# Gate and up by Strassen's block products, with h through DRAM and down as its own phase

## What was changed

Gate and up are made in blocks: two chunks of inner rows (256) by a pair of token groups (1024 tokens), both halves of the 512 features. Such a block is a 2 x 2 by 2 x 2 block product, and it is computed with seven part products (Strassen's scheme in Winograd's form) in place of eight. S1 to S4 are sums of weight blocks, T1 to T4 sums of x1 blocks; all 14 operands are split into high and low parts. VectorE adds the parts as they leave the banks. Blocks go gate, up for pair 0, then gate, up for pair 1, then the next two chunks. The operands of all 2048 tokens stay in SBUF; the weights w1 and w3 are loaded a second time, and each unit of 256 rows is built, turned and split in one of three slots. h is stored to DRAM and loaded again in a separate down phase, whose first group also has the turning and splitting of W2. The x1 blocks are all turned on TensorE from SBUF. The identity is added to the attention weight, which replaces the addition of x, and ScalarE applies the attention layer norm. The core of the diff:

```diff
...
+PARTS = ((A11, B11, 0, True), (S2, T2, 1, True), (S3, T3, 2, True), (A12, B21, 0, False),
+         (S1, T1, 3, True), (A22, T4, 2, False), (S4, B22, 3, False))
+N_PARTS = len(PARTS)
...
+            def load_unit(u):
+                sp.wait_ge(w_turned, 2 * (u - 2) + 2)
+                load_rows(raw[:, u % 2], u % 2, 2 * (u // 2), raw_loaded[u % 2])
...
+                    sp.wait_ge(down_done, TPG * (b - 1))
+                n = 4 * (b // 2) + q_of(j % 2, b % 2)
+                sp.wait_ge(h_stored[n], 16 * (j // 2 + 1))
+                src = h_dram[j * P:(j + 1) * P, b * GROUP:(b + 1) * GROUP]
...
-            def load_x1(g):
...
+            def x1_sums(kk):
+
+                b = x_raw[1]
+                pool.wait_ge(x1_act[1], 4 * kk + 2)
+                pool.tensor_tensor(b[:, T1, kk, LO, :], b[:, B12, kk, LO, :], b[:, B11, kk, LO, :], ALU.subtract).then_inc(x1_pool[1], 1)
+                pool.wait_ge(x1_act[1], 4 * kk + 3)
+                pool.wait_ge(x1_pool[1], 4 * kk + 1)
+                pool.tensor_tensor(b[:, T3, kk, LO, :], b[:, B22, kk, LO, :], b[:, B12, kk, LO, :], ALU.subtract).then_inc(x1_pool[1], 1)
+                pool.tensor_tensor(b[:, T2, kk, LO, :], b[:, B22, kk, LO, :], b[:, T1, kk, LO, :], ALU.subtract).then_inc(x1_pool[1], 1)
+                pool.wait_ge(x1_act[1], 4 * kk + 4)
+                pool.wait_ge(x1_pool[1], 4 * kk + 3)
+                pool.tensor_tensor(b[:, T4, kk, LO, :], b[:, B21, kk, LO, :], b[:, T2, kk, LO, :], ALU.subtract).then_inc(x1_pool[1], 1)
...
+            def normalise(t):
+                a = t % TPG
+                act.wait_ge(rstd_ready, 2 * t + 2)
+                act.activation(x1_rows_of(t), at_banks[t % 3][:], ACT.Identity, bias=shift[:, a:a + 1],
+                               scale=rstd[:, a:a + 1]).then_inc(normed, 1)
...
+            def w_hi_rest(u):
+                act.wait_ge(w_step, u * A_STEPS + A_S4)
+                copy(w_ops[:, u % W_SLOTS, S3:S4 + 1, HI, :], w_ops_raw[:, u % W_SLOTS, S3:S4 + 1, LO, :], w_act)
...
+            def copy_p1(k):
...
+                copy(sums[:, k % 2, P1_COPY, :], out_banks[0][:], p1_copied)
...
+            def add_identity(a):
+
+                diagonal = aw[:, a, a * P:(a + 1) * P]
+                dve.wait_ge(aw_masked, a + 1)
+                dve.tensor_tensor(diagonal, diagonal, ident[:], ALU.add).then_inc(aw_ready, 1)
...
+            def build_rows(u, chunk):
+
+                m = u % 2
+                dve.wait_ge(signed, u + 1)
+                part = raw[:, m, chunk]
+                dve.scalar_tensor_tensor(out=part[:, DIFF, :], in0=part[:, DIFF, :], scalar=scale[:, m:m + 1],
+                                         in1=part[:, BASE, :], op0=ALU.mult, op1=ALU.add).then_inc(w_built, 1)
...
+                    x0_operand(1, X0_LO11)
...
+            def w_sum(u, step):
+                r, o, n = w_ops_raw[:, u % W_SLOTS], w_ops[:, u % W_SLOTS], u * A_STEPS
+                a1 = turn_banks[2 * (u % 2) + 1]
+                if step == A_S1:
+                    dve.wait_ge(w_act, u * A_ACTS + ACT_A_COPY)
+                    dve.tensor_tensor(r[:, S1, LO, :], r[:, A21, LO, :], r[:, A22, LO, :], ALU.add).then_inc(w_step, 1)
+                if step == A_S3:
+                    dve.wait_ge(w_act, u * A_ACTS + ACT_A_HI)
+                    dve.wait_ge(w_step, n + A_S1)
+                    dve.tensor_tensor(r[:, S3, LO, :], a1[:, 0:HALF], r[:, A21, LO, :], ALU.subtract).then_inc(w_step, 1)
+                if step == A_S2:
+                    dve.tensor_tensor(r[:, S2, LO, :], r[:, S1, LO, :], a1[:, 0:HALF], ALU.subtract).then_inc(w_step, 1)
+                if step == A_S4:
+                    dve.wait_ge(w_step, n + A_S2)
+                    dve.tensor_tensor(r[:, S4, LO, :], a1[:, HALF:HID], r[:, S2, LO, :], ALU.subtract).then_inc(w_step, 1)
+                if step == A_LO:
+                    dve.tensor_tensor(o[:, A11:A12 + 1, LO, :], a1[:].rearrange("p (n c) -> p n c", n=2),
+                                      o[:, A11:A12 + 1, HI, :].bitcast(FP32), ALU.subtract).then_inc(w_step, 1)
+                if step == A_REST:
+                    dve.wait_ge(w_act, u * A_ACTS + ACT_A_REST)
+                    dve.tensor_tensor(o[:, S3:S4 + 1, LO, :], r[:, S3:S4 + 1, LO, :], o[:, S3:S4 + 1, HI, :].bitcast(FP32),
+                                      ALU.subtract).then_inc(w_step, 1)
+
+            x0_operand(1, X0_T3)
+            x0_operand(1, X0_T2)
+            x0_operand(1, X0_LO22)
+            x0_operand(1, X0_T4)
+            x0_operand(1, X0_LO21)
+            w_sum(0, A_S1)
+            w_sum(0, A_S3)
+            w_sum(0, A_S2)
+            w_sum(0, A_S4)
+            w_sum(0, A_LO)
+            x0_operand(0, X0_LOT)
+            w_sum(0, A_REST)
+            x0_operand(1, X0_LOT)
+
...
+            def add_part(k, what):
+                b, n = sums[:, k % 2], SUMS * k
+                gate = gate_or_up(k) == 0
+                to = 4 * pair_of(k)
+                if what == SUM_U2:
+                    dve.wait_ge(part_done, N_PARTS * k + DONE_P6)
+                    dve.wait_ge(p1_copied, k + 1)
+                    dve.tensor_tensor(b[:, U2_AT, :], b[:, P1_COPY, :], out_banks[1][:], ALU.add).then_inc(summed, 1)
+                if what == SUM_U3:
+                    dve.wait_ge(part_done, N_PARTS * k + DONE_P7)
+                    dve.wait_ge(summed, n + SUM_U2)
...
+                if what == SUM_C22:
+                    dve.wait_ge(part_done, N_PARTS * k + DONE_P5)
+                    dve.wait_ge(summed, n + SUM_U3)
+                    dst = h[:, to + Q22, :] if gate else b[:, U3_AT, :]
+                    dve.tensor_tensor(dst, b[:, U3_AT, :], out_banks[3][:], ALU.add).then_inc(summed, 1)
+                if what == SUM_C21:
+                    dve.wait_ge(part_done, N_PARTS * k + DONE_P4)
+                    dst = h[:, to + Q21, :] if gate else b[:, P1_COPY, :]
+                    dve.tensor_tensor(dst, b[:, U2_AT, :], out_banks[2][:], ALU.add).then_inc(summed, 1)
+                if what == SUM_C12:
+                    dve.wait_ge(part_done, N_PARTS * k + DONE_P3)
+                    dst = h[:, to + Q12, :] if gate else b[:, U2_AT, :]
+                    dve.tensor_tensor(dst, b[:, U2_AT, :], out_banks[3][:], ALU.add).then_inc(summed, 1)
...
+            def multiply(k, q):
+                b, to = sums[:, k % 2], h[:, 4 * pair_of(k) + q, :]
+                dve.wait_ge(silu_done, 4 * (k // 2) + q + 1)
+                if q == Q11:
+                    dve.wait_ge(part_done, N_PARTS * k + DONE_P2)
+                    src = out_banks[0][:]
+                else:
+                    dve.wait_ge(summed, SUMS * k + {Q22: SUM_C22, Q21: SUM_C21, Q12: SUM_C12}[q])
+                    src = b[:, {Q22: U3_AT, Q21: P1_COPY, Q12: U2_AT}[q], :]
...
+            def x1_lo(kk, blocks, after):
+
+                dve.wait_ge(x1_pool[1], 4 * kk + 4)
+                dve.wait_ge(x1_hi_done, after)
+                dve.tensor_tensor(x_ops[1][:, blocks, kk, LO, :], x_raw[1][:, blocks, kk, LO, :], x_ops[1][:, blocks, kk, HI, :].bitcast(FP32),
+                                  ALU.subtract).then_inc(x1_step[1], 1)
...
-            def turn_x1(g, c):
-
-                dve.wait_ge(x1_loaded[c], 16 * X1_LOADS * g)
-                if c >= 1:
-                    dve.wait_ge(x1_turned, (g - 1) * KC + c)
-                elif isinstance(g, int):
-                    dve.wait_ge(h_lo_done, h_chunks_in(0))
-                dve.transpose(x1_turned_to[c], x1_blocks[:, c, :]).then_inc(x1_turned, 1)
-
...
+            def turn_unit(u):
...
+                    turn(turn_banks[2 * (u % 2) + n], [raw[:, u % 2, chunk, DIFF, c * P:(c + 1) * P] for c in range(KC)], w_turned)
...
+            def claim(k, part):
+                n = N_PARTS
+                if k == 0:
+
+                    if part == 0:
+                        pe.wait_ge(normed, TILES - 2)
+                    if part == 1:
+                        pe.wait_ge(normed, TILES - 1)
+                    if part == 2:
+                        pe.wait_ge(normed, TILES)
+                elif part == 0:
+                    pe.wait_ge(silu_done if gate_or_up(k - 1) == 0 else h_done, 4 * ((k - 1) // 2) + Q11 + 1)
+                elif part == 1:
+                    pe.wait_ge(summed, SUMS * (k - 1) + SUM_U2)
+                elif part == 2:
+                    pe.wait_ge(summed, SUMS * (k - 1) + SUM_C21)
+                elif part == 4:
+                    pe.wait_ge(summed, SUMS * (k - 1) + SUM_C12)
+                if part == 3:
+                    pe.wait_ge(p1_copied, k + 1)
+                if part == 5:
+                    pe.wait_ge(summed, SUMS * k + SUM_U3)
+                if part == 6:
+                    pe.wait_ge(summed, SUMS * k + SUM_C22)
+
+            def operands(k, part):
+                p, u = pair_of(k), 2 * chunks_of(k) + gate_or_up(k)
+                if p == 0 and part == 0:
```

(208 more changed lines are left out.)

1191 lines of the change are left out of this document (663 added, 528 removed).

## The program it belongs to

```python
def _binary_diff_weight(w, base):
    d = w - base
    coeff = jnp.mean(jnp.abs(d))
    return base + coeff * jnp.sign(d)

# attention part: the mask drops 32x32 blocks of the weight
w_masked = weight * elem_mask.astype(weight.dtype)
x = _layernorm(x + jnp.einsum('bsk,nk->bsn', x, w_masked))
# FFN part
W1, W2, W3 = (_binary_diff_weight(w, m) for w, m in ((w1, mean_w1), (w2, mean_w2), (w3, mean_w3)))
gate = jnp.einsum('bsh,ih->bsi', x, W1)
up = jnp.einsum('bsh,ih->bsi', x, W3)
h = jax.nn.silu(gate) * up
x = _layernorm(x + jnp.einsum('bsi,hi->bsh', h, W2))
```

## Where the time went without the edit

| what | value |
|---|---|
| time, median of 3 runs | 558.72 us (557.55 to 558.86) |
| span of the profiled execution | 556.8 us |
| PE (TensorE) busy | 540.3 us, 97% |
| DVE (VectorE) busy | 243.7 us, 44% |
| ACT (ScalarE) busy | 158.2 us, 28% |
| POOL (GpSimd) busy | 76.6 us, 14% |
| chain that ended last | PE 87%, DVE 6%, DMA 3%, ACT 2% |
| HBM read / written | 36.70 MB / 8.39 MB |

### Profiler output for the unedited kernel

One profiled execution on the slowest core, in us unless ns is written; L12 is line 12 of the kernel. 1 busy time (PEld: TensorE's weight loads), 2 busy tenths in 40 slices (PEclk: granted clock), 3 DMA queues, 4 the chain that ended last, 5 costly groups with the idle time before them and its releaser, 6 DMA issues.

```text
span 556.8 us, 6702 instructions
## 1 busy us (share of the span) xinstructions
PE 540.3 (97%) x2486; PEld 445.0 (80%) x2486; DVE 243.7 (44%) x388; ACT 158.2 (28%) x278; POOL 76.6 (14%) x110
## 2 busy tenths in 40 slices
PE   5999989999999999999999999999999999999995
PEld 4777768788888888888888888888888888888883
DVE  5677898775555684111311452113113611111116
ACT  3333586844444532111111211111112111111110
POOL 1565576600000001000000020000000200000002
PEclk9999999999999999999999999999999999999998
DMA  8898999900000407000000071000000210000002
GB/s 318 315 308 297 324 353 292 257 30 1 0 2 0 77 16 176 37 0 1 0 0 1 8 162 56 0 0 0 0 0 0 107 44 0 0 0 1 0 0 76
DMA packets 58148, 45.35 MB, mean 81 GB/s; under 512 B 26896, under 2 KB 41232, under 8 KB 58128
## 3 DMA queue, kind: packets, MB, share of 16 engines
q1 hardware_dynamic: 58128, 45.10, 26.6%
HBM read 36.70 MB, written 8.39 MB: 81 GB/s over the span
## 4 chain that ended last, share of the span: by engine, by line
PE 87%; DVE 6%; DMA 3%; ACT 2%; issue 1%; SPq 0%; POOL 0%; DVEq 0%; POOLq 0%; ACTq 0%
PE gate L752 29%; PE up L752 28%; PE down L752 27%; PE transposed L746 4%; DMA x<-L_attn_data 2%; DVE w_row L624 1%; DVE y L558 1%; DMA attn_mask<-L_attn_mask 1%; DVE y L569 1%; DVE stats L562 1%; DVE weights_split L540 1%; ACT down L434 1%; DVE x_split L540 0%; ACT weights_staged L442 0%; DVE attn_weight L528 0%
## 5 line engine op out<-in xcount | busy, mean ns | idle before, releaser
L752 PE MATMUL gate<-x_split,weights_split 128*128 128x512 f32 x672 | 163.1, 392 | 0.3 <-DVE h L639 0.2
L752 PE MATMUL up<-x_split,weights_split 128*128 128x512 f32 x672 | 163.1, 391 | 0.0
L752 PEld LDWEIGHTS gate<-x_split,weights_split 128*128 128x128 f32 x672 | 125.1, 188 | 26.4 <-issue 0.4
L752 PEld LDWEIGHTS up<-x_split,weights_split 128*128 128x128 f32 x672 | 125.2, 188 | 25.7
L639 DVE TENSOR_TENSOR h<-h,up 128x512 f32<-128x512 f32 x52 | 35.7, 686 | 215.1 <-PE up L752 215.1
L752 PE MATMUL down<-weights_split,h_split 128*128 128x512 f32 x480 | 118.1, 392 | 0.0
L752 PEld LDWEIGHTS down<-weights_split,h_split 128*128 128x128 f32 x480 | 89.2, 188 | 18.3
L468 ACT ACTIVATE h<-gate 128x512 f32<-128x512 f32 x52 | 31.1, 598 | 160.4 <-PE gate L752 160.4
L381 POOL TENSOR_TENSOR var_eps<-moments,epsilon 128x1 f32<-128x1 f32 x32 | 7.3, 229 | 450.0 <-DVE moments L565 450.0
L372 POOL TENSOR_TENSOR weights_staged<-weights_staged 128x512 f32<-128x512 f32 (+1 forms) x32 | 50.0, 1577 | 23.5 <-DMA weights_staged<-L_ffn_mean_w 23.5
L752 PE MATMUL down<-weights_split,h_split_third 128*128 128x512 f32 x192 | 48.1, 389 | 0.0
(11 more groups left out here) (65 smaller groups left out, 277.9 us busy)
## 6 DMA issues: line engine op xcount, KB each, us to landing
weights_staged<-L_ffn_w SPq DMA_DIRECT2D x14, 512.0 KB, 6.2
weights_staged<-L_ffn_mean_w SPq DMA_DIRECT2D x14, 512.0 KB, 7.4
x<-L_attn_data SPq DMA_DIRECT2D x16, 256.0 KB, 5.1
x_scratch<-y SPq DMA_DIRECT2D x16, 256.0 KB, 4.8
y<-x_scratch SPq DMA_DIRECT2D x4, 1024.0 KB, 5.6
out<-y SPq DMA_DIRECT2D x16, 256.0 KB, 2.3
weights_staged<-L_ffn_w SPq DMA_DIRECT2D x4, 896.0 KB, 10.2
weights_staged<-L_ffn_mean_w SPq DMA_DIRECT2D x4, 896.0 KB, 10.1
```

The lines of the kernel that those rows point to most:

```text
L752: done = pe.matmul(dst, lhs(l), rhs(r), start=first and n == 0, stop=last and n == 2)
```

## On the chip

Slower: a run takes 2.8% more time than it did.

The changed kernel takes 573.72 us (median of 4 runs, 573.44 to 579.12) against 558.79 us before (557.55 to 561.21). The ratio is 1.0275, 95% interval 1.0225 to 1.0325: slower, where 542 us and faster was predicted.

What follows compares the result with a forecast made beforehand. TensorE bounds the kernel: 38 us of products leave, 6 us of turns come, 1 us is saved at the end, giving 526 us always fed; 14 us at the start and 2 us for bank reads make 542 us, range 530 to 557.

Steps and rivals of the forecast that it cites:

- That Strassen takes 168 products, 38 us, from TensorE: Gate and up: products fall from 1344 to 1176, so 168 at 0.226 us, 38 us, leave TensorE.
- That the steady part would be fed: Steady blocks: two take TensorE about 20 us, VectorE some 15 us, so it fits; 2 us allowed for reading the last part's bank.
- The rival: Every block: VectorE misses the last part's bank deadline, about 0.7 us in each of 28 and more; 564 us; slower given 0.08.
- That the old start's idle time would grow by 14 us: Start, behind attention's last product: stalls of about 6, 4, perhaps 3 and about 4 us, less 3 us of old idle time.
- The four stalls that the prediction named: Start: waits before the first block product, before the second product, for unit 1 and before block 2.
- the 3 us that the prediction had put down for unit 1: Start: unit 1 waits for W3's mean, its rows and its sums, perhaps 3 us.
- Before the first block product: After attention's last product: VectorE's statistics step, about five subtractions, four half-size sums and first low part, about 6 us.
- Before the second product: Start: low parts of 2048, 1024 and 2048 elements, at 1.21 us per 1024, precede it; 4 us more.
- before the third block: Before block 2: pair 1's operand sums on GpSimd at 1.35 us each, then four wide low parts; about 4 us.
- That the h transfers and the change of phase cost nothing: Down phase: the h transfers fit under 38 us of down work per group; no time was added for them.
- The end: Kernel's end: one output tile rather than four in a row saves perhaps 1 of the 7 us in which TensorE has stopped.

## Looking back

### Why the prediction was wrong

**The main cause.** TensorE was starved while the operands of the first blocks were made, and ran at its lower clock behind the waits. With 0.226 us for a product and 0.12 us for a turn, its work before the third block's first product makes 78 us; in the trace it takes 120, from 15.8 to 136.0 us, so 42 us are lost there. The prediction had 17 us of stalls in this part (14 more than the 3 us of idle time of the old start). The missing 25 us are most of the 32 us between the predicted 542 us and the measured 573.7. With the x1 operands of all blocks left out (their turns, copies, sums, high and low parts), the kernel took 540.9 us, 32.8 less; its 64 turns account for 8 us of this, and the third block began at 106.6 instead of 136.0 us. With the operands of the second pair of token groups alone left out it took 557.9 us. In the run without any x1 operand some 20 us stay lost before the third block, with waits for the first two units of weights. No order tried with all the work in place was faster than the kernel before (558.8 us); the best took 565.2.

**That Strassen takes 168 products, 38 us, from TensorE: right.** TensorE executed 120 matrix instructions fewer, 168 products less and 48 turns more. Its busy time fell by 17 us, from 540.3 to 523.3 us, and not by the 38 - 6 = 32 us of this work, as some of the rest ran at the lower clock.

**That the steady part would be fed: right.** In 200 to 300 us the changed kernel does 462 products and turns in 100 busy us at a granted clock of 1.00, so two blocks take 20 us. VectorE is busy for 74 us of the 100, near the 15 us in 20 that were predicted, though the working behind them was wrong: nine operations of 0.69 us and five us of weight work make 11 us. The trace has 14 such operations in two blocks. The rival, that VectorE would read the last part's bank too late in every block and the kernel would take 564 us, did not come about. The kernel came out slower, but not in this way.

**That the old start's idle time would grow by 14 us: the step that failed.** The four stalls that the prediction named add up to 17 us, and to 16.7 us in the trace. What it left out is 11 us of other waits, 9 of them inside the attention part, and 14 us beyond all waits, some 10 of them low clock between 60 and 136 us. The runs show three things that the sum did not have:

- Waits inside the attention part. The prediction began its stalls behind attention's last product. In the trace that product starts at 85.8 us, later than the old kernel's first gate product (72.2 us). The x1 of the first pair of token groups is turned in eight groups of four turns, which stand in TensorE's order between the attention tiles and go through three banks. From the fourth on, each needs a bank that ScalarE or VectorE must have read; the sixth and seventh need one that VectorE reads only after that tile's statistics and three or two more operations. TensorE waits 1.6, 2.9, 2.7 and 0.7 us, and the next attention tile waits with it. With the last three of the eight groups one tile later each, the kernel took 565.2 us, 8.5 less.
- The granted clock. It fell from 1.00 to 0.50, that is from 2.4 to 1.2 GHz, after TensorE had worked for 3.2 us of the four from 68 us and for 1.3 us of the four from 72 us, and fell again behind the waits of 7.1 and 6.7 us. Twelve attention products then took 4.68 instead of 2.99 us, six block products 2.90 instead of 1.63. With 76 useless products put into the waits, the clock stayed at 1.00 up to 94 us and the kernel took 568.9 us, 4.8 less. The prediction had priced each wait by its length alone. The Trainium skill, "TensorE: Matmul & The Clock Gate", section "HAM oscillation — how this bites in real kernels", tells of a matmul loop that waits for data: each wait lets the clock fall, and the next work starts slow. The trace agrees for the waits of 7.1 and 6.7 us; in the attention part the clock fell although no single wait was longer than 2.9 us.
- Work on one engine stretched by another. Two 512-wide builds of weight rows on VectorE took 4.40 us while GpSimd was subtracting, and TensorE waited 2.0 us for them. In the two runs without the second pair's x1 operands GpSimd was idle at that point; the same two builds took 1.4 us, and that wait was gone. This is part of the 3 us that the prediction had put down for unit 1.

Each of the four named stalls was of the right kind, but not each of the right length. Before the first block product TensorE waited 7.1 us (6 predicted). Before the second product 4 us were predicted, though the low parts priced there (2048, 1024 and 2048 elements at 1.21 us per 1024) make 6 us. They took 5.9 us in the trace, but TensorE had the first product and 16 turns to do in that time and did not wait. For the second unit of weights it waited 2.0 and 0.9 us (3 predicted), before the third block 6.7 us (4 predicted). That the sum of the four came out at 17 us is luck. The stall before the first block product had been put down to x1's sums and the first unit of weights alike. With no x1 operand at all it was still 7.8 us, so the weights alone are enough to hold it. With the first unit made earlier it fell to 2.3 us, but the kernel took 572.4 us, within noise of 573.7, as the low parts of x1 and later waits came next.

**That the h transfers and the change of phase cost nothing: wrong, by some 9 us.** By the same two prices 13 us are lost behind the third block's start, 9 of them between 380 and 420 us, where the last blocks turn into down. There TensorE waits 1.3, 0.8 and 1.4 us for W2's rows and 2.5 us for the first low parts of h, and the granted clock is 0.91. With six of these preparations moved forward on VectorE the kernel took 575.1 us, no less; there TensorE waited 4.0 us in one piece for a W2 chunk whose load had been issued behind four h stores. That the order of the loads is what sets this stretch was read from the trace and not tried by itself.

**The end: right.** TensorE stops 6 us before the end of the span, against 7 before.

So the change wins 38 - 6 = 32 us of work on TensorE and 1 us at the end, and loses 42 - 3 = 39 us at the start and 13 behind it. This gives 19 us more, and 15 are measured; the 4 us between are the error of an account with two rounded prices.

### What to carry to other kernels

A change that cuts the work of a fully fed engine is judged by its first and last blocks: list what must be made before the first product, on which engine, and at which places in the order of the fed engine its own preparatory pieces stand, since a turn that waits for a bank also holds back the products behind it. Price a wait of TensorE with what follows it at the lower clock, and look at short waits in a row as at long ones. Where a gap is cut by moving one producer, ask which producer ends next: a wait of 7.1 us was cut to 2.3 here and the time hardly moved.

### What the hardware showed beyond what was expected

TensorE's lower clock level came not only behind the long waits but also in the attention part, with waits of 2.9 and 2.7 us a few us apart; in the run with three groups of turns one tile later, which has neither wait, it stayed at 1.00 up to 80 us.

A VectorE operation with two operands in SBUF took up to 2.83 us while GpSimd worked, where its median is 0.75 us. The row of this line (min/median/max ns) and the two engines side by side:

```profile
L781 DVE SCALAR_TENSOR_TENSOR w_raw<-w_raw,scale x28: 741/749/2833, 75.1 to 352.3; 128x512 f32<-128x512 f32 x28
```

```profile
103.13 4.40 DVE L781 SCALAR_TENSOR_TENSOR w_raw<-w_raw,scale 128x512 f32<-128x512 f32 x2
...
104.19 2.80 POOL L422 TENSOR_TENSOR w_raw<-w_raw 128x1024 f32<-128x1024 f32 x1
```

The Trainium skill, "SBUF — State Buffer", section "Who interferes with whom", says that a VectorE instruction with two SBUF inputs contends with a GpSimd instruction that reads SBUF, as its second input comes through a read interface that both share. Both instructions here read two SBUF operands, and the trace agrees: 4.40 us for two of 0.75. So do the runs around it: the same pair took 4.41 us in the run with three groups of turns one tile later, where GpSimd worked beside it too, and 1.41 and 1.42 us in the two runs in which GpSimd was idle then.
